# The transposes of the attention probabilities on 113 instead of 128 partitions and columns, in a Swin block on 8 cores

## The chip, the cores and the metric

The kernel runs on the 8 cores of one Trainium2 chip. Each core computes 4 of the 32 images with the same program; the cores exchange nothing. The metric is the device time of the slowest core, in microseconds (us).

## The reference, cut to what matters

The input is a batch of 32 images of 56 x 56 pixels with 128 channels. A 3 x 3 depthwise convolution is followed by one shifted-window transformer block: windows of 7 x 7 pixels (49 tokens), shifted by 3, 8 heads of 16 channels, then an MLP with 512 hidden channels.

```python
x = conv3x3_depthwise(x, kernel_without_centre) + x
y = roll(layernorm(x) * norm1_w + norm1_b, (-3, -3))
q, k, v = qkv of the 64 windows per image, 49 tokens, 8 heads of 16
attn = softmax(q @ k.T * 16 ** -0.5 + bias + mask)       # 49 x 49 per head
x = x + roll(proj(attn @ v), (3, 3))
x = x + fc2(gelu(fc1(layernorm(x) * norm2_w + norm2_b)))
```

## The kernel before, in words

The program is written by engine, with semaphores set by hand. The unit of work is a strip: one row of 8 windows, 7 x 56 = 392 tokens, with the channels on the 128 partitions. A core has 4 images x 8 strips = 32 strips. Each engine runs a loop over steps `t`, and in a step a list of operations written out by hand, each on a strip of its own age: the software pipeline is some 5 strips deep. The last strip of an image needs 504 columns of convolution instead of 392, as its rows come from two places.

**Scores.** TensorE multiplies q by k for each of 8 windows, 4 groups of channels (two heads each) and 2 windows of a pair (line 879), 49 queries by 2 x 49 keys. The two windows of a pair lie one above the other in PSUM: queries of the even window on partitions 0 to 48, those of the odd one on 64 to 112. Partitions 49 to 63 and 113 to 127 hold no query. VectorE adds bias and mask (L723, `add_table`), takes maxima (L728, L732); GpSimd subtracts them (L348, L353), ScalarE takes exponentials (L473, L479), VectorE sums and inverts (L739, L744, L749, L754), and GpSimd writes the probabilities (L360 for groups 0 and 1, L365 for groups 2 and 3) into `prob`, 64 columns for the 49 keys of a head; columns 49 to 63 are zero.

**Transposes.** `transposes` (L889) turns one pair of windows and one group: 128 partitions of queries by 2 x 64 columns of keys become 128 partitions of keys by 128 columns of queries in PSUM. `prob` is the stationary operand, which a weight load puts into the array, and the identity `ident` is the moving operand. A strip has 4 groups x 4 pairs = 16 transposes. `transposes_0` and `transposes_1` (the first 8) stand ahead of the scores of the next strip in TensorE's list, `transposes_2` behind them as the last item of the step, and `transposes_3` as the first item of the next step. ScalarE copies the results to SBUF (L483 `copy_prob_t_0` for groups 0 and 1, L489 `copy_prob_t_1` for groups 2 and 3); it reads 49 of each 64 columns of queries:

```python
act.activation(prob_t[:, 2:4, :, :, :].rearrange("p g n e k -> p (g n e) k"),
               two_banks("transposes_1").rearrange("p g (n k) -> p (g n) k", k=64)[:, :, 0:N],
               ACT.Copy).then_inc(pt_ready[1], 1)
```

Then `prob_by_v` (L970) multiplies by v, and the projection (L976), the residual (L761), the second layer norm (L980, L984) and the MLP follow.

**Order around the change.** TensorE's list of a step, with the age of the strip left out: transposes_3, fc1_2 (L1006, L1007, L1009), fc1_0 (L989 to L991), fc1_1 (L997 to L999), fc1_3 (L1015 to L1017), prob_by_v (L970), product_v (L922), projection (L976), product_q and product_k (L906 to L914), centre_2 (L980), centre_1 (L897), fc2_0 (L1024), variance_2 (L984), fc2_1 (L1028), variance_1 (L901), fc2_2 (L1031), fc2_3 (L1035), transposes_0, transposes_1, scores (L879), transposes_2. `fc1_1` writes the PSUM bank that group 2 of the transposes was in, so it waits for `pt_ready[1]`, that is for L489. `fc1_2` waits before its third product (L1009) for GpSimd's low part of z (L370). `transposes_0` waits for L360, `transposes_2` for L365. VectorE's `residual_2` (L772), `normalise_1` (L708) and the tap ahead of L723 (L660) stand in this order before `add_table`.

ScalarE's list of a step: log_1 (L438), copy_k_odd (L461), root_1 (L442), high_2 (L511), copy_prob_t_0 (L483), the load of the Gelu table (L538), copy_prob_t_1 (L489), gelu_2, high_1 (L446), gelu_0, gelu_1, gelu_3, attention (L495), the load of the log and exp table (L541), copy_v_even, exponentials_0, copy_q, square_2, exponentials_1, copy_k_even, square_1, log_2, root_2.

In the prologue L844 makes the hidden features of the relative bias (2 partitions), and L864 multiplies the weights of fc1 by a vector, one moving column for 128 columns of weights. An fp32 matmul leaves two records in the trace, a transpose one.

Of the kernel before, what the change touches and what calls it, by code (L numbers as in the profile page):

```python
# [20 lines left out]
N = WS * WS  # L21
# [2 lines left out]
FIRST_EDGE = 2  # L24
WARMERS, SPARE, IDLE_BANK = 16, 7, 6
GROUPS = C // 32
HID = 4 * C
HB = HID // C
REL = 2 * WS - 1
# [23 lines left out]
def build(nc, x, columns, pairs, qkv_centre, win_mask, late, rel_rows, out):  # L53
    with ExitStack() as ctx:
        def sb(name, shape, dt=F32):
            return ctx.enter_context(nc.sbuf_tensor(name, shape, dt))
# [7 lines left out]
        qkv_centre_sb = sb("qkv_centre_sb", [C, 3 * C + C])  # L64
        late_sb = sb("late_sb", [C, C + 2 * HID + C])
        wmask = sb("wmask", [C, 2, PAIRS, N])

        def column(name, n=0):
            return columns_sb[:, AT[name].start + n:AT[name].start + n + 1]

        qkv_raw, centre = qkv_centre_sb[:, 0:3 * C], qkv_centre_sb[:, 3 * C:]
        wproj, fc1_raw = late_sb[:, 0:C], late_sb[:, C:C + HID]
        wfc2 = late_sb[:, C + HID:C + 2 * HID].rearrange("p (n c) -> p n c", n=HB)
        ident = late_sb[:, C + 2 * HID:]
        ln1_w, ln1_b, ln2_w, ln2_b = column("norm1_w"), column("norm1_b"), column("norm2_w"), column("norm2_b")
# [8 lines left out]
        wqk_r = sb("wqk_r", [C, 2, 2 * C], F32R)  # L84
        wfc1 = sb("wfc1", [C, HID])
        wfc1_r = sb("wfc1_r", [C, 2, HID], F32R)
# [15 lines left out]
        bias_q = sb("bias_q", [C, N, HEADS])  # L102
        table = sb("table", [C, 2, GROUPS, PAIRS * 2 * N])

# [9 lines left out]
        q = sb("q", [C, 2, TOK + 64 - N])  # L114
        k = sb("k", [C, 2, PER, 2, N])
        v = sb("v", [C, VS, PER, C])
        soft = sb("soft", [C, SOFTS, GROUPS, PAIRS * 2 * N])
        neg_max = sb("neg_max", [C, GROUPS * PAIRS * 2])
        den = sb("den", [C, GROUPS * PAIRS * 2])
        inv_den = sb("inv_den", [C, GROUPS * PAIRS * 2])  # L120
        prob = sb("prob", [C, 2, GROUPS * PAIRS * 2, 64])
        prob_t = sb("prob_t", [C, GROUPS, PAIRS, 2, N])
# [709 lines left out]
        def _(pe):  # L832
# [10 lines left out]
            for n in range(2):  # L843
                ins = pe.matmul(ps_s[:, 0, n * 256:n * 256 + REL * REL], w1_sb[:, n * C:(n + 1) * C], feat[:, 0, :],  # L844
                                start=True, stop=True)
# [3 lines left out]
            for n in range(3):  # L849
                ins = pe.matmul(ps_s[:, 2, n:n + 1], qkv_raw[:, n * C:(n + 1) * C], ln1_b, start=True, stop=True)  # L850
            ins.then_inc(bias_mm, 1)
            pe.wait_ge(hidden_ready, 1)
            for r, (r0, r1) in enumerate(((0, C), (C, REL * REL))):
                for n in range(2):
                    ins = pe.matmul(ps_s[0:r1 - r0, 1, r * HEADS:(r + 1) * HEADS], hidden[:, n, r0:r1], w2_sb[:, n, :],
                                    start=n == 0, stop=n == 1)
# [28 lines left out]
            def transposes(n, g, to):  # L885

                for p in range(PAIRS):
                    m = (g * PAIRS + p) * 2
                    ins = pe.transpose(to[:, p * 128:(p + 1) * 128],  # L889
                                       prob[:, n % 2, m:m + 2, :].rearrange("q e k -> q (e k)"), ident)  # L890
                return ins

            def centre_1(n):
# [45 lines left out]
            def transposes_0(n):  # L939
                if n == 0:  # L940
                    pe.wait_ge(set_consts, 3)
                    pe.wait_ge(biases_ready, 1)
                pe.wait_ge(prob_ready[0], n + 1)
                after(pe, lnv2_ready, n)
                transposes(n, 0, ps_all[:, BANK["transposes_0"] + 0, :]).then_inc(pt_mm[0], 1)

            def transposes_1(n):
                if n == 0:
                    pe.wait_ge(set_consts, 3)
                    pe.wait_ge(biases_ready, 1)  # L950
                transposes(n, 1, ps_all[:, BANK["transposes_0"] + 1, :]).then_inc(pt_mm[1], 1)

            def transposes_2(n):
                if n == 0:
                    pe.wait_ge(set_consts, 3)
                    pe.wait_ge(biases_ready, 1)
                pe.wait_ge(prob_ready[1], n + 1)
                after(pe, y_ready, n + 3)
                after(pe, out_ready, n - 1)
                transposes(n, 2, ps_all[:, BANK["transposes_1"] + 0, :]).then_inc(pt_mm[2], 1)  # L960
# [166 lines left out]
```

## Time and profile before

| what | us |
|---|---|
| median of 3 runs | 510.88 |
| lowest and highest | 510.7, 511.35 |
| the profiled execution, its own time | 511.2 |
| its span on the slowest core (core 1) | 509.4 |
| spans of the other cores | 507.7 to 508.4 |
| TensorE, VectorE, ScalarE, GpSimd busy | 487.3, 460.9, 456.7, 312.6 |

The span runs from the first to the last instruction of the slowest core; the rest of the execution's time lies around it. The granted clock of TensorE was 0.98 of full speed on average and 1.00 in the steady state. Busy time is the union of an engine's records. Matmul records are long, as each holds the way through the array, so that two neighbours overlap: a busy TensorE can still be one that waits. PE is TensorE's matmuls and PEld its weight loads, DVE is VectorE, ACT ScalarE, POOL GpSimd. L889 is line 889 of the kernel. In a view in order of time, neighbouring records of one line stand as one row with their count; the first number is the start and the second the time from the first record's start to the last one's end.

### The profile page before, as it was taken

The numbers are of one execution on the slowest core, as the hardware profiler recorded it, in microseconds if no ns is written. First come the engines' busy times: TensorE is split into PE (matmuls) and PEld (weight loads), VectorE is DVE, ScalarE is ACT, GpSimd is POOL, SyncE is SP. The second block draws the span as 40 slices with busy tenths as digits, with TensorE's granted clock in tenths as the row PEclk, the third lists the DMA queues.
The fourth block names the chain that finished last, engine by engine and source line by source line (L and its number), as shares of the span: only waits on it lengthen the run. The fifth ranks groups of instructions, "written<-read, shape, count | busy, mean of one in ns | idle before, by whom it ended". The sixth has DMA issues, their size and how long they took to land.

```text
span 509.4 us, 15827 instructions; the slowest of 8 cores (507.7 to 509.4 us)
## 1 busy us (share of the span) xinstructions
PE 487.3 (96%) x6888; PEld 363.4 (71%) x6888; DVE 460.9 (90%) x679; ACT 456.7 (90%) x750; POOL 312.6 (61%) x208
## 2 busy tenths in 40 slices
PE   7876899999999999999999999999999999999886
PEld 7665577777777777777777777777777777777653
DVE  6898899999999999999999999999999999986621
ACT  3425999999999999999999999999999999999974
POOL 4136777666766676666766676667666676665530
PEclk9687999999999999999999999999999999999999
DMA  7350122222221122222211221222211220000000
GB/s 184 100 185 6 58 93 77 63 79 80 78 76 31 69 91 65 77 79 78 79 62 38 76 93 62 78 79 79 77 50 49 79 91 1 19 19 18 17 17 33
DMA packets 18692, 34.21 MB, mean 67 GB/s; under 512 B 1803, under 2 KB 16830, under 8 KB 18622
## 3 DMA queue, kind: packets, MB, share of 16 engines
q1 hardware_dynamic: 18622, 33.19, 20.4%
q8 instruction: 55, 0.90, 0.7%
q14 instruction: 15, 0.12, 0.1%
HBM read 26.68 MB, written 6.43 MB: 65 GB/s over the span
## 4 chain that ended last, share of the span: by engine, by line
PE 75%; DVE 15%; issue 3%; POOL 3%; DMA 1%; ACT 1%; POOLq 0%; SPq 0%; ACTq 0%; DVEq 0%
PE ps_all L889 11%; PE ps_all L879 5%; PE ps_all L922 5%; DVE acc L660 5%; PE ps_all L976 4%; PE ps_all L970 4%; PE ps_all L1024 4%; PE ps_all L901 3%; PE ps_all L897 3%; PE ps_all L980 3%; PE ps_all L984 3%; PE ps_all L1035 3%; PE ps_all L1028 3%; PE ps_all L1031 3%; PE ps_all L997 2%
## 5 line engine op out<-in xcount | busy, mean ns | idle before, releaser
L660 DVE SCALAR_TENSOR_TENSOR acc<-x_in,columns_sb,acc 128x392 f32<-128x392 f32 (+1 forms) x192 | 133.6, 696 | 1.5
L360 POOL TENSOR_TENSOR prob<-soft,inv_den 128x784 f32<-128x784 f32 x32 | 56.7, 1771 | 74.5 <-DVE inv_den L744 74.5
L344 POOL TENSOR_TENSOR y_r<-y,y_r 128x392 fp32r<-128x392 f32 x32 | 33.9, 1061 | 77.9 <-ACT y_r L446 77.9
L889 PE MATMUL ps_all<-late_sb,prob 128*128 128x128 f32 x512 | 70.0, 281 | 2.8 <-POOL prob L360 1.5
L889 PEld LDWEIGHTS ps_all<-late_sb,prob 128*128 128x128 f32 x512 | 58.4, 143 | 19.3 <-issue 6.9
L365 POOL TENSOR_TENSOR prob<-soft,inv_den 128x784 f32<-128x784 f32 x32 | 55.4, 1731 | 13.8 <-DVE inv_den L754 13.8
L723 DVE TENSOR_TENSOR soft<-ps_all,table 128x1568 f32<-128x1568 f32 x32 | 57.3, 1789 | 5.5 <-PE ps_all L879 3.5
L348 POOL TENSOR_TENSOR soft<-soft,neg_max 128x784 f32<-128x784 f32 x32 | 58.0, 1814 | 4.1 <-DVE neg_max L728 4.1
L353 POOL TENSOR_TENSOR soft<-soft,neg_max 128x784 f32<-128x784 f32 x32 | 57.5, 1798 | 0.0
L370 POOL TENSOR_TENSOR z_r<-z,z_r 128x392 fp32r<-128x392 f32 x32 | 42.1, 1316 | 10.7 <-ACT z_r L511 10.7
L541 ACT ACT_TABLE_LOAD x32 | 41.1, 1283 | 0.6
L538 ACT ACT_TABLE_LOAD x32 | 41.1, 1283 | 0.6
L657 DVE SCALAR_TENSOR_TENSOR acc<-x_in,columns_sb 128x392 f32<-128x392 f32 (+1 forms) x32 | 37.5, 1172 | 0.7 <-DMA x_in<-in_x 0.7
L922 PE MATMUL ps_all<-wv,y 128*49 128x64 f32 x1024 | 36.1, 224 | 1.9 <-DVE y L708 1.8
L922 PEld LDWEIGHTS ps_all<-wv,y 128*49 128x49 f32 x1024 | 31.3, 126 | 4.4 <-DVE y L708 2.4
L879 PE MATMUL ps_all<-k,q 32*49 32x98 f32 (+1 forms) x2048 | 33.6, 255 | 0.4 <-ACT k L461 0.4
L483 ACT ACTIVATE prob_t<-ps_all 128x784 f32<-128x784 f32 x32 | 26.4, 825 | 7.4 <-PE ps_all L889 7.4
L739 DVE TENSOR_REDUCE den<-soft 128x16 f32<-128x784 f32 x32 | 31.0, 970 | 2.0 <-ACT soft L473 1.0
L901 PE MATMUL ps_all<-sq,mean_w 128*128 128x392 f32 x64 | 27.7, 516 | 5.2 <-ACT sq L434 5.2
L761 DVE SCALAR_TENSOR_TENSOR x<-ps_all,b_proj,x 128x392 f32<-128x392 f32 x32 | 20.0, 625 | 14.0 <-PE ps_all L976 13.8
L749 DVE TENSOR_REDUCE den<-soft 128x16 f32<-128x784 f32 x32 | 30.8, 964 | 1.2 <-ACT soft L479 1.2
L970 PEld LDWEIGHTS ps_all<-prob_t,v 128*32 128x32 f32 x2048 | 25.1, 110 | 9.3 <-issue 8.0
(147 smaller groups left out, 1331.5 us busy)
## 6 DMA issues: line engine op xcount, KB each, us to landing
x_in<-in_x SPq DMA_DIRECT2D x28, 756.0 KB, 4.8
out_y<-y_out SPq DMA_DIRECT2D x32, 196.0 KB, 1.9
x_in<-in_x SPq DMA_DIRECT2D x4, 924.0 KB, 5.2
late_sb<-in_late SPq DMA_DIRECT2D x1, 640.0 KB, 5.3
qkv_centre_sb<-in_qkv_centre SPq DMA_DIRECT2D x1, 256.0 KB, 7.2
wmask<-in_win_mask SPq DMA_DIRECT2D x1, 196.0 KB, 11.0
bias_q<-rel_rows SPq DMA_DIRECT2D x7, 10.7 KB
bias_q<-bias_q SPq DMA_DIRECT2D x1, 75.0 KB
```

The costliest lines, as they stand in the source:

```text
L348: pool.tensor_tensor(half_of_soft(n, 0), half_of_soft(n, 0), per_row(neg_max, 0), ALU.add)\
L353: pool.tensor_tensor(half_of_soft(n, 1), half_of_soft(n, 1), per_row(neg_max, 1), ALU.add)\
L360: pool.tensor_tensor(prob[:, n % 2, 0 * ROWS_H:1 * ROWS_H, 0:N], half_of_soft(n, 0), per_row(inv_den, 0), ALU.mult).then_inc(prob_ready[0], 1)
L365: pool.tensor_tensor(prob[:, n % 2, 1 * ROWS_H:2 * ROWS_H, 0:N], half_of_soft(n, 1), per_row(inv_den, 1), ALU.mult).then_inc(prob_ready[1], 1)
L370: pool.tensor_tensor(z_r[:, 1, :], z[:], z_r[:, 0, :].bitcast(F32), ALU.subtract).then_inc(z_lo, 1)
L660: return dve.scalar_tensor_tensor(out=sums, in0=src(dy, dx), scalar=scale, in1=sums, op0=ALU.mult, op1=ALU.add)
L723: dve.tensor_tensor(soft[:, n % SOFTS, :, :], all_scores(), table[:, int(n % PER == PER - 1), :, :], ALU.add).then_inc(biased, 1)
L879: ins = pe.matmul(ps_s[64 * e:64 * e + queries, g, p * 2 * N:(p + 1) * 2 * N], q[at, n % 2, w * N:w * N + queries], k[at, n % 2, w, :, :]. ...
L889: ins = pe.transpose(to[:, p * 128:(p + 1) * 128], prob[:, n % 2, m:m + 2, :].rearrange("q e k -> q (e k)"), ident)
L901: pe.matmul(ps("variance_1"), mean_w[:], sq1[:], start=True, stop=True).then_inc(var1_mm, 1)
L922: ins = pe.matmul(bank("product_v")[64 * h:64 * h + N, w * 64:(w + 1) * 64], y[:, w * N:(w + 1) * N], wv[:, h, :], start=True, stop=True)
L970: ins = pe.matmul(bank("prob_by_v")[32 * g:32 * g + 32, w * N:(w + 1) * N], v[:, n % VS, w, 32 * g:32 * g + 32], prob_t[:, g, w // 2, w % ...
```

## The change

One constant is added, `QUERIES` = 64 + 49 = 113, the partitions up to the last query of the odd window. Each transpose then reads 113 partitions of `prob` and multiplies by a 113 x 113 identity: the stationary operand has 113 partitions by 128 columns, the moving one 113 partitions by 113 columns, and of each 128 columns in PSUM the last 15 are no longer written. The number, order, semaphores and PSUM addresses of the transposes stay.

```diff
+QUERIES = 64 + N
...
                 for p in range(PAIRS):
                     m = (g * PAIRS + p) * 2
-                    ins = pe.transpose(to[:, p * 128:(p + 1) * 128],
-                                       prob[:, n % 2, m:m + 2, :].rearrange("q e k -> q (e k)"), ident)
+                    ins = pe.transpose(to[:, p * 128:p * 128 + QUERIES],
+                                       prob[0:QUERIES, n % 2, m:m + 2, :].rearrange("q e k -> q (e k)"),
+                                       ident[0:QUERIES, 0:QUERIES])
                 return ins
```

## Rows read from the trace of the kernel before

In the row of windows the columns are the stretch, its length, and then the busy time (and instructions) of PE, PEld, DVE, ACT and POOL, the granted clock, DMA's share and GB/s.

**Rows 1.** The page: busy time, and the chain that ended last by line.

```profile
PE 487.3 (96%) x6888; PEld 363.4 (71%) x6888; DVE 460.9 (90%) x679; ACT 456.7 (90%) x750; POOL 312.6 (61%) x208
...
PE ps_all L889 11%; PE ps_all L879 5%; PE ps_all L922 5%; DVE acc L660 5%; PE ps_all L976 4%; PE ps_all L970 4%; PE ps_all L1024 4%; PE ps_all L901 3%; PE ps_all L897 3%; PE ps_all L980 3%; PE ps_all L984 3%; PE ps_all L1035 3%; PE ps_all L1028 3%; PE ps_all L1031 3%; PE ps_all L997 2%
```

**Rows 2.** Busy time in one steady step: its length, then each engine.

```profile
245.48:259.83 14.35, 14.35 (x215) 10.76 (x213) 14.08 (x20) 14.01 (x24) 9.43 (x7) 1.00 0.23 70
```

**Rows 3.** TensorE in order of time, one steady step: start, length, line.

```profile
245.32 1.04 PE L889 MATMUL ps_all<-late_sb,prob 128*128 128x128 f32 x8
246.28 1.03 PE L879 MATMUL ps_all<-k,q 32*49 32x98 f32 x64
247.25 1.09 PE L889 MATMUL ps_all<-late_sb,prob 128*128 128x128 f32 x8
...
249.07 0.34 PE L991 MATMUL ps_all<-z_r,wfc_r 128*128 128x392 f32 x1
249.41 0.45 PE L997 MATMUL ps_all<-z_r,wfc_r 128*128 128x392 f32 x1
...
259.66 1.04 PE L889 MATMUL ps_all<-late_sb,prob 128*128 128x128 f32 x8
```

**Rows 4.** Who waited for whom over the run: us, times, longest.

```profile
PEld ps_all L997 <- ACT prob_t L489: 8.4, 26, 0.5
...
ACT prob_t L483 <- PE ps_all L889: 7.4, 31, 1.1
...
ACT prob_t L489 <- PE ps_all L889: 2.6, 1, 2.6
```

**Rows 5.** ScalarE in order of time, same step; in brackets the idle before.

```profile
246.39 0.82 ACT L483 ACTIVATE prob_t<-ps_all 128x784 f32<-128x784 f32 x1 [0.19 <-PE ps_all L889]
...
248.53 0.83 ACT L489 ACTIVATE prob_t<-ps_all 128x784 f32<-128x784 f32 x1
```

**Rows 6.** Line L889, the transposes: duration in ns, min/median/max.

```profile
L889 PEld LDWEIGHTS ps_all<-late_sb,prob x512: 137/140/231, 42.7 to 489.6; 128*128 128x128 f32 x171
L889 PE MATMUL ps_all<-late_sb,prob x512: 272/273/475, 42.8 to 489.7; 128*128 128x128 f32 x171
```

**Rows 7.** The chain that ended last, around an image's last strip.

```profile
216.66 1.86 POOL prob L365
...
218.56 1.09 PE ps_all L889 x8
...
220.02 0.42 PE ps_all L1009
...
230.47 0.66 PE ps_all L1035 x2
```

**Rows 8.** TensorE in order of time: fp32 products of 1 and of 49 columns.

```profile
26.80 1.05 PE L864 MATMUL ps_all<-columns_sb,late_sb 128*128 128x1 f32 x8
...
250.68 0.92 PE L970 MATMUL ps_all<-prob_t,v 128*32 128x49 f32 x64
```

**Rows 9.** Line L864, products with one moving column: ns, min/median/max.

```profile
L864 PEld LDWEIGHTS ps_all<-columns_sb,late_sb x8: 186/192/192, 26.8 to 27.6; 128*128 128x128 f32 x8
L864 PE MATMUL ps_all<-columns_sb,late_sb x8: 250/250/271, 26.8 to 27.6; 128*128 128x1 f32 x8
```

**Rows 10.** Weight loads by line and shape: busy us, mean ns.

```profile
L844 PEld LDWEIGHTS ps_all<-feat,pairs_sb 2*128 2x128 f32 x4 | 0.6, 184 | 0.8 <-issue 0.8
```

**Rows 11.** VectorE in order of time, ahead of the table's addition L723.

```profile
246.06 0.56 DVE L708 TENSOR_TENSOR y<-ps_all,rstd 128x392 f32<-128x392 f32 x1
246.53 0.73 DVE L660 SCALAR_TENSOR_TENSOR acc<-x_in,columns_sb,acc 128x392 f32<-128x392 f32 x1
247.35 1.79 DVE L723 TENSOR_TENSOR soft<-ps_all,table 128x1568 f32<-128x1568 f32 x1
```

**Rows 12.** Weight loads in order of time, strip 1's second 8 transposes.

```profile
60.11 0.86 PEld L889 LDWEIGHTS ps_all<-late_sb,prob 128*128 128x128 f32 x8 [0.24 <-POOL prob L365]
```

**Rows 13.** TensorE in order of time, strip 0's first 8 transposes.

```profile
42.77 1.94 PE L889 MATMUL ps_all<-late_sb,prob 128*128 128x128 f32 x8 [0.73 <-POOL prob L360]
```

## The prediction

> **What bounds the kernel now.** I read the page first: TensorE is busy 96% of the span, VectorE and ScalarE 90% each, and the changed line, L889, alone makes up 11% of the chain that ended last [rows 1]. That reads as if every transpose were on the path. Next the windows. In the steady state a step (one strip) lasts 14.35 us; TensorE is busy through all of it, VectorE for 14.08 and ScalarE for 14.01 [rows 2]. So TensorE leads with the other two close behind, and a gain on it can be swallowed quickly.
>
> A busy TensorE row says little about stalls, as each matmul record has a long tail. So I went through one step in order of time. The first 8 transposes (groups 0 and 1) start at 245.32, the scores at 246.28, the second 8 (groups 2 and 3) at 247.25 [rows 3]. Records of fp32r matmuls start 0.18 apart there: L991 starts at 249.07, so L997 could stream at 249.25. It starts at 249.41, and its record is 0.45 long where L991's is 0.34, so it streams at about 249.52: **a stall of 0.26 us in each step**. The view of waits says for what: L997 waits for the copy of the probabilities on ScalarE, L489, 26 times [rows 4]. On ScalarE that copy is the last of a packed row: copy L483 starts at 246.39, a table load follows, and copy L489 starts at 248.53 and lasts 0.83 [rows 5]. And L483 had been waiting for the first 8 transposes, which end at 245.32 + 1.04 = 246.36; it does so in 31 of 32 steps [rows 3 to 5].
>
> The loop that sets the period is therefore: end of the first 8 transposes (246.36), 3.16 us of ScalarE and the handover until L997 streams (249.52), then TensorE without a stall up to the end of the next first 8 transposes (259.66 + 1.04 = 260.70). 3.16 + 11.18 = 14.34. **The second 8 transposes lie beside the ScalarE row, not in the loop.**
>
> **What one transpose gains.** The change keeps 512 transposes and 512 weight loads. The probabilities are the stationary operand: still 128 columns, on 113 partitions. The identity is the moving operand: 113 columns for 128. Nothing else is added, moved or made to wait; the columns of PSUM left unwritten are read by nobody. So the question is which operand paces a transpose. Eight take 1.04 us, the last of them 0.27, so they start (1.04 − 0.27) / 7 = 0.110 us apart [rows 3, 6].
>
> For the moving side: two fp32 records of 392 columns fill 0.66 of the chain, 0.33 each, 0.84 ns a column [rows 7]. 128 columns at 0.84 make 108 ns, and 110 is seen. For the weight side: fp32 products with one moving column, where nothing but the load of 128 columns is left, start (1.05 − 0.25) / 7 = 0.114 apart [rows 8]. Both sides fit, so the pace alone does not decide it. Two rows do. The load record of a transpose is 137 ns at the least and 140 in the median; that of the fp32 products is 192 [rows 6, 9]. If those 192 hold 110 ns of loading and 80 of latency, a transpose's load is about 60 ns long and hidden. And a record that has to wait for its weights shows it: with one column it lasts 250 ns, though it streams next to nothing; a transpose lasts 273 in the median and none less than 272, though the first of each group follows a matmul of 0.33 us and has had time enough for its load [rows 6, 9]. I therefore take the moving side as the pace: 15 columns less at 0.84 ns give **12.5 ns per transpose**. The bounds: nothing, if the load paces it; 12.9 ns, if the whole 110 scale with the columns. The 15 partitions less I cost at nothing: a load from 2 partitions lasts 184 ns, one from 128 192 [rows 9, 10].
>
> A rule speaks against the change. The Trainium skill, "TensorE: Matmul & The Clock Gate", section "LDWEIGHTS (loading the stationary operand)", has a load last its columns divided by 1.2 per ns, whatever the partitions; that is 107 ns for 128 columns, which this change leaves at 128. By that rule the pace would stay at 110 ns and the sum would be nothing. The trace agrees for the fp32 products and, by the shorter record, seems not to for transposes.
>
> **The sum.** In a steady step the first 8 transposes end 8 × 12.5 = 100 ns earlier; the ScalarE row starts 100 ns earlier and L997 with it: period 14.25. The second 8 also end 100 ns earlier, but L997 still waits for L489, so its stall grows from 0.26 to 0.36: worth nothing. VectorE must follow. Its L723 starts at 247.35, when the scores are there, while the tap before it ends at 246.53 + 0.73 = 247.26; an instruction that nothing holds starts 0.09 before the end of its neighbour (246.06 + 0.56 against 246.53), so L723 could have come at 247.17 [rows 11]. That is 0.18 to spare, less a handover, and 0.10 is needed. ScalarE idles 0.19 ahead of L483 [rows 5], which covers 0.10.
>
> Not every step pays. In the step with the last strip of an image the taps work on 504 columns instead of 392, and the chain leaves TensorE for VectorE and GpSimd: POOL L365 ends at 218.52, the second 8 transposes start at 218.56 and L1009, 0.42 for the usual 0.18, comes 0.24 late [rows 7]. Between scores and L1009 a shorter transpose changes nothing. There are 4 such steps. Strip 1 is alike: its second 8 wait for POOL L365 and start at 60.11 [rows 12]. In strip 0 the transposes run at half the pace, 8 in 1.94, and L489 waits 2.6 for the second 8 there, once in the run [rows 4, 13], so all 16 lie on the path, and 15 columns are worth 25 ns each: 0.40. That leaves 32 − 1 − 1 − 4 = 26 strips at 0.10. The drain keeps the same loop.
>
> 26 × 0.10 + 0.40 = **3.0 us**. The profiled execution took 511.2 (span 509.4 and 1.8 around it), so 508.2; it lay 0.3 above the median of the runs, 510.88, so **507.9**. If other details shift two or three steps, it is 507.4 to 508.4.
>
> **The rivals.**
> *The load paces the transposes.* For it: 0.114 for a bare load of 128 columns, next to 0.110; against it the 140 ns record. It gives 510.9, at most 0.3 either way. In effect the change would not do what it says. It is also the skill's rule above. Chance 0.20.
> *VectorE takes over.* It is busy 14.08 of 14.35 and some of the rest are handovers. If only 0.05 of a step can be given up, the gain is 26 × 0.05 + 0.4 = 1.7: 509.2. For it: the next engine is 2% away; against it: the 0.18 ahead of L723 is a wait for TensorE and shrinks with the change. Chance 0.08.
> *Every transpose pays,* as the page's 11% suggests: 512 × 12.5 ns = 6.4, 504.5. Against it stands the stall at L997, in nearly every step. Chance 0.05.
> *Slower: the load is no longer hidden,* because an odd count of columns, or a partition count that is no multiple of 32, makes the load wait for the stream. Then a transpose costs 94 + 3 + 60 = 157 ns for 110; the first 8 of a step lose 0.38 at once, the second 8 eat the 0.26 stall and lose 0.12: 0.5 × 26 + some 1 for the others = 14, 525. Any pace above 110 ns decides for it. Against it: products of 49 columns, odd as well, keep the pace: 64 of them, four side by side, take 0.92 with a tail of some 0.2 [rows 8], 45 ns for each four, where the columns alone make 41. Nothing in the trace has 113 partitions. Chance 0.06.
>
> **How the numbers follow.** The forecast has 0.61. It, VectorE's case and the one of all transposes make it faster: 0.74. A measurement of this kernel can tell some 0.2%, 1.0 us, from no change; the load's case lies within it: 0.20. Slower: 0.06. The range runs from 507.0, the forecast's end with a little of the full gain, to 511.1, the load's case: with VectorE's case that is 0.89. It can't be cut to 0.8, as leaving out the load's case would leave 0.69.
>
> **What would show it.** Right: 8 transposes in 0.26 + 7 × 0.097 = 0.94 us, load records still near 140, L997's wait for L489 grown by 0.1, three steps in 42.75 rather than 43.05, ScalarE still waiting ahead of L483. The pace falls but the step stays: look for VectorE without idle time. Transposes still 0.110 apart: the load's case. Step down by 0.2: the stall at L997 was not a stall. Load records starting after the previous stream: the slower case.

## The result and the profile after

The changed kernel takes 509.25 us in the median, the kernel before 511.06 beside it on the same chip: a ratio of **0.9964** (0.9950 to 0.9978). It is faster by 1.8 us, 0.36%, where 3.0 were forecast; 509.25 lies in the range, 1.35 above the forecast. It is also the number that the rival "VectorE takes over" gave (509.2), so the total alone doesn't say which of them held; the steps below do. Two of the six executions took 526.4 and 569.8 with some cores at a lower granted clock; here and below the medians count such executions, the ratios and the means of the cores leave them out. The profiled execution took 509.18 with a span of 507.4 on core 1, against 511.2 and 509.4, on core 1 too. On the other cores the span is 504.9 to 507.3, where it was 507.7 to 508.4: before, seven cores lay within 0.7, now the eight are spread over 2.5.

The page of the changed kernel, busy time and the chain by line:

```profile
PE 480.9 (95%) x6888; PEld 356.9 (70%) x6888; DVE 462.5 (91%) x679; ACT 457.0 (90%) x750; POOL 312.2 (62%) x208
...
PE ps_all L924 5%; ACT L539 5%; PE ps_all L972 5%; PE ps_all L978 4%; DVE acc L661 4%; PE ps_all L890 4%; ACT prob_t L490 3%; PE ps_all L903 3%; PE ps_all L899 3%; PE ps_all L1026 3%; PE ps_all L982 3%; PE ps_all L986 3%; PE ps_all L1037 3%; ACT prob_t L484 3%; PE ps_all L1030 3%
```

Lines behind the changed ones have moved on by one or two: L889 is L890 now, L483 and L489 are L484 and L490, L879 is L880, L997 is L999, L970 is L972, L723 is L724. In the chain the transposes fell from 11% [rows 1] to 4%, and ScalarE's row (L484, the table load L539, L490) came in. Yet the path itself is the same in both kernels, as the experiments e1 and e2 below show; what differs is the size of the stall. In e1, with the stall as small as before, the chain stays on TensorE and the transposes have 9% of it; in e2, with the larger stall and the old period, ScalarE has 12%. A chain that follows a busy TensorE back can pass over a small stall.

The transposes themselves, by their line (minimum, median and maximum in ns):

```profile
L890 PEld LDWEIGHTS ps_all<-late_sb,prob x512: 137/140/231, 42.6 to 487.6; 113*128 113x128 f32 x171
L890 PE MATMUL ps_all<-late_sb,prob x512: 257/260/448, 42.6 to 487.7; 113*128 113x113 f32 x171
```

The loads are as long as before and the matmuls 13 ns shorter in the median (273 to 260) [rows 6]. TensorE in order of time, one steady step:

```profile
244.84 0.94 PE L890 MATMUL ps_all<-late_sb,prob 113*128 113x113 f32 x8
...
248.40 0.34 PE L993 MATMUL ps_all<-z_r,wfc_r 128*128 128x392 f32 x1
248.83 0.45 PE L999 MATMUL ps_all<-z_r,wfc_r 128*128 128x392 f32 x1
```

Eight transposes take 0.94 for 1.04 [rows 3], and L999 streams at 248.94 (248.83 and the 0.11 by which its record is longer) where it could at 248.58: by the reckoning of the prediction the stall is 0.36, as forecast. The waits of core 1 (us, times, longest):

```profile
PEld ps_all L999 <- ACT prob_t L490: 10.6, 26, 0.5
```

This wait was 8.4 us in 26 steps [rows 4]: it grew by 2.2, 0.085 in each. The chain of waits through one steady step, in order of time:

```profile
245.00 0.79 PE ps_all L890 x8
...
245.81 0.83 ACT prob_t L484
...
246.65 1.28 ACT L539
...
247.95 0.84 ACT prob_t L490
248.78 0.04 issue
248.83 0.45 PE ps_all L999
...
250.17 0.85 PE ps_all L972 x64
251.02 1.03 PE ps_all L924 x32
...
259.25 0.79 PE ps_all L890 x8
```

This is the loop of the forecast, now plain to see: first 8 transposes, ScalarE's row, L999, TensorE up to the next first 8, 14.25 from 245.00 to 259.25. The window of such a step, with the columns of [rows 2]:

```profile
244.95:259.20 14.25, 14.16 (x215) 10.57 (x214) 14.08 (x21) 14.02 (x24) 9.43 (x7) 1.00 0.21 71
```

VectorE and ScalarE are as busy as before, in a step shorter by 0.10. At an image's last strip the chain now runs over GpSimd alone, from L366 to the low part of z (L371) and L1011; before, it had passed from GpSimd over the second 8 transposes to L1009 [rows 7]. The wait of L1011 for L371 grew from 2.2 to 2.6 us over the run, and these steps are no shorter (14.96 in both kernels). The chain there:

```profile
216.27 1.85 POOL prob L366
218.12 1.44 POOL z_r L371
219.56 0.04 issue
219.61 0.45 PE ps_all L1011
```

**Where the rest went.** The start of the table's addition marks the strips. Of the kernel before, on core 1, strips 0 to 3 and strip 30 (start, length):

```profile
31.27 1.78 DVE L723 TENSOR_TENSOR soft<-ps_all,table 128x1568 f32<-128x1568 f32 x1
46.34 1.79 DVE L723 TENSOR_TENSOR soft<-ps_all,table 128x1568 f32<-128x1568 f32 x1 [1.51 <-PE ps_all L879]
60.40 1.78 DVE L723 TENSOR_TENSOR soft<-ps_all,table 128x1568 f32<-128x1568 f32 x1
74.57 1.79 DVE L723 TENSOR_TENSOR soft<-ps_all,table 128x1568 f32<-128x1568 f32 x1
...
463.15 1.79 DVE L723 TENSOR_TENSOR soft<-ps_all,table 128x1568 f32<-128x1568 f32 x1 [0.74 <-PE ps_all L879]
```

The same of the changed kernel:

```profile
31.09 1.78 DVE L724 TENSOR_TENSOR soft<-ps_all,table 128x1568 f32<-128x1568 f32 x1
45.95 1.79 DVE L724 TENSOR_TENSOR soft<-ps_all,table 128x1568 f32<-128x1568 f32 x1
60.95 1.78 DVE L724 TENSOR_TENSOR soft<-ps_all,table 128x1568 f32<-128x1568 f32 x1
74.98 1.79 DVE L724 TENSOR_TENSOR soft<-ps_all,table 128x1568 f32<-128x1568 f32 x1
...
461.31 1.79 DVE L724 TENSOR_TENSOR soft<-ps_all,table 128x1568 f32<-128x1568 f32 x1 [0.64 <-PE ps_all L880]
```

From strip 3 to strip 30 it is 388.58 before and 386.33 now, 2.25 less. From strip 30 to the end of the span it is 46.25 and 46.09, 0.16 less. On the other cores the two are 2.2 to 2.5 and 0.1 to 0.3: **2.3 to 2.7 us are gained in every core, 2.5 on average**. The start of strip 3 is 0.41 later: strip 1 comes 0.21 sooner after strip 0 (14.86 for 15.07), strip 2 comes 0.94 later after strip 1 (15.00 for 14.06), strip 3 again 0.14 sooner. 0.18 were ahead of strip 0. The sum is 2.0, the difference of the two spans.

The windows from 45 to 60 us tell why. Of the kernel before, cores 0 and 1 (the seventh number is the granted clock):

```profile
45.00:60.00 15.00, 12.05 (x220) 8.22 (x205) 14.37 (x21) 12.29 (x20) 9.62 (x7) 1.00 0.17 54
...
45.00:60.00 15.00, 12.16 (x256) 8.59 (x240) 12.39 (x19) 11.31 (x19) 9.19 (x6) 0.90 0.17 54
```

Of the changed kernel, cores 0, 1 and 3:

```profile
45.00:60.00 15.00, 12.46 (x200) 9.01 (x192) 13.62 (x20) 10.91 (x19) 8.09 (x6) 0.78 0.18 54
...
45.00:60.00 15.00, 12.52 (x213) 9.10 (x204) 13.73 (x20) 10.54 (x19) 7.88 (x6) 0.76 0.16 53
...
45.00:60.00 15.00, 11.99 (x203) 8.32 (x203) 14.70 (x20) 12.55 (x20) 9.83 (x7) 0.97 0.18 54
```

TensorE waits 4.2 us for ScalarE's square (L903 for L435) up to 40.6 on core 1, and 1.9 to 4.2 on the others, and there the granted clock falls to 0.50 (1.2 GHz). The same wait stands in the kernel before, 2.8 to 4.2 us by core, and the clock falls there too. But it was back at 1.00 (2.4 GHz) by 45 to 47 us on most cores, and seven of eight show 0.95 to 1.00 in this window. Now five of eight (0, 1, 2, 5, 7) show 0.76 to 0.78, as it is back at 52 only, and it is these whose strip 3 starts at 74.4 to 75.0 rather than at 72.6 to 73.4. From strip 1 to strip 2 these five take 14.8 to 15.1 us, the other three 13.9 to 14.1, and the cores of the kernel before 13.4 to 14.1. The chain of core 1 runs there at half the pace:

```profile
42.59 1.74 PE ps_all L890 x8
44.33 1.51 PE ps_all L880 x64
45.84 1.71 PE ps_all L890 x8
...
47.58 0.83 ACT prob_t L490
...
48.45 1.53 PE ps_all L972 x64
49.99 1.88 PE ps_all L924 x32
```

The same two products in the kernel before, core 1, in order of time:

```profile
49.04 0.92 PE L970 MATMUL ps_all<-prob_t,v 128*32 128x49 f32 x64 [0.91 <-ACT prob_t L489]
49.89 1.10 PE L922 MATMUL ps_all<-wv,y 128*49 128x64 f32 x32
```

Shorter transposes did come in strip 0: 1.74 for 1.94 [rows 13]. But L972 and L924 behind them, which ran at full pace before, take 1.53 and 1.88 here. Whether the shorter transposes are the reason, or the clock of one execution is chance, one trace can't say; the executions of all runs can (below, "Strip 0 alone"). The time of a run is that of the slowest of eight cores, so one late core is enough.

### The profile page after: what moved, and what is told of

Same layout as the page of the kernel before. It is cut to its first block, busy times and chain, and to the rows that moved or that the text cites. A ratio compares the mean times of both kernels' runs of the same rounds, so it can differ in the third digit from the quotient of the medians.

```text
span 507.4 us, 15827 instructions; the slowest of 8 cores (504.9 to 507.4 us)
## 1 busy us (share of the span) xinstructions
PE 480.9 (95%) x6888; PEld 356.9 (70%) x6888; DVE 462.5 (91%) x679; ACT 457.0 (90%) x750; POOL 312.2 (62%) x208
## 4 chain that ended last, share of the span: by engine, by line
PE 59%; DVE 16%; ACT 14%; POOL 4%; issue 4%; DMA 1%; SPq 0%; POOLq 0%; ACTq 0%; DVEq 0%
PE ps_all L924 5%; ACT L539 5%; PE ps_all L972 5%; PE ps_all L978 4%; DVE acc L661 4%; PE ps_all L890 4%; ACT prob_t L490 3%; PE ps_all L903 3%; PE ps_all L899 3%; PE ps_all L1026 3%; PE ps_all L982 3%; PE ps_all L986 3%; PE ps_all L1037 3%; ACT prob_t L484 3%; PE ps_all L1030 3%
## 5 line engine op out<-in xcount | busy, mean ns | idle before, releaser
L890 PEld LDWEIGHTS ps_all<-late_sb,prob 113*128 113x128 f32 x512 | 53.5, 143 | 19.9 <-issue 6.7
L890 PE MATMUL ps_all<-late_sb,prob 113*128 113x113 f32 x512 | 63.4, 268 | 3.1 <-POOL prob L366 1.8
L366 POOL TENSOR_TENSOR prob<-soft,inv_den 128x784 f32<-128x784 f32 x32 | 55.4, 1731 | 13.8 <-DVE inv_den L755 13.8
L724 DVE TENSOR_TENSOR soft<-ps_all,table 128x1568 f32<-128x1568 f32 x32 | 57.3, 1790 | 1.9 <-PE ps_all L880 1.8
L371 POOL TENSOR_TENSOR z_r<-z,z_r 128x392 fp32r<-128x392 f32 x32 | 42.4, 1324 | 10.6 <-ACT z_r L512 10.6
L924 PE MATMUL ps_all<-wv,y 128*49 128x64 f32 x1024 | 36.5, 226 | 1.7 <-DVE y L709 1.6
L924 PEld LDWEIGHTS ps_all<-wv,y 128*49 128x49 f32 x1024 | 31.7, 127 | 4.3 <-DVE y L709 2.2
L880 PE MATMUL ps_all<-k,q 32*49 32x98 f32 (+1 forms) x2048 | 33.6, 255 | 0.4 <-ACT k L462 0.4
L903 PE MATMUL ps_all<-sq,mean_w 128*128 128x392 f32 x64 | 28.1, 522 | 5.7 <-ACT sq L435 5.7
L762 DVE SCALAR_TENSOR_TENSOR x<-ps_all,b_proj,x 128x392 f32<-128x392 f32 x32 | 20.0, 625 | 14.3 <-PE ps_all L978 14.1
L972 PEld LDWEIGHTS ps_all<-prob_t,v 128*32 128x32 f32 x2048 | 25.7, 112 | 9.3 <-issue 8.0
L972 PE MATMUL ps_all<-prob_t,v 128*32 128x49 f32 x2048 | 30.1, 211 | 0.9 <-ACT prob_t L490 0.9
## 6 DMA issues: line engine op xcount, KB each, us to landing
bias_q<-rel_rows SPq DMA_DIRECT2D x7, 10.7 KB
```

The costliest lines, as they stand in the source:

```text
L366: pool.tensor_tensor(prob[:, n % 2, 1 * ROWS_H:2 * ROWS_H, 0:N], half_of_soft(n, 1), per_row(inv_den, 1), ALU.mult).then_inc(prob_ready[1], 1)
L371: pool.tensor_tensor(z_r[:, 1, :], z[:], z_r[:, 0, :].bitcast(F32), ALU.subtract).then_inc(z_lo, 1)
L724: dve.tensor_tensor(soft[:, n % SOFTS, :, :], all_scores(), table[:, int(n % PER == PER - 1), :, :], ALU.add).then_inc(biased, 1)
L890: ins = pe.transpose(to[:, p * 128:p * 128 + QUERIES], prob[0:QUERIES, n % 2, m:m + 2, :].rearrange("q e k -> q (e k)"), ident[0:QUERIES, ...
L903: pe.matmul(ps("variance_1"), mean_w[:], sq1[:], start=True, stop=True).then_inc(var1_mm, 1)
L924: ins = pe.matmul(bank("product_v")[64 * h:64 * h + N, w * 64:(w + 1) * 64], y[:, w * N:(w + 1) * N], wv[:, h, :], start=True, stop=True)
```

## The experiments

**Theory 1** is the prediction with its term for strip 0 replaced: each transpose 12.5 ns shorter by its moving side, the first 8 of a strip alone in the loop, 2.5 us; and in strip 0 nothing gained, or some lost, because TensorE's clock comes back later on some core. The rivals are named with each experiment. The comparisons are with the kernel before on the same chip, its medians 510.88 to 511.19. "Mean of the cores" is the mean span of all eight cores over the executions, 508.25 for the kernel before; it moves less by chance than the slowest core does. Diffs are against the changed kernel, and "..." marks what is cut.

**Which half pays.** Groups 2 and 3 back at 128, groups 0 and 1 left at 113 (e1; the diff), and the reverse (e2, with `g >= 2`):

```diff
-                    ins = pe.transpose(to[:, p * 128:p * 128 + QUERIES],
-                                       prob[0:QUERIES, n % 2, m:m + 2, :].rearrange("q e k -> q (e k)"),
-                                       ident[0:QUERIES, 0:QUERIES])
+                    rows = QUERIES if g < 2 else C
+                    ins = pe.transpose(to[:, p * 128:p * 128 + rows],
+                                       prob[0:rows, n % 2, m:m + 2, :].rearrange("q e k -> q (e k)"),
+                                       ident[0:rows, 0:rows])
```

> The changed kernel, with groups 2 and 3 (the second 8 transposes of a strip) back at 128 columns. My theory (only the first 8 transposes of a strip lie in the loop that sets the period): steady steps stay at 14.25 us as with the whole change, and L999's wait for L490 goes back from some 0.36 to 0.26 a step. Rival (each transpose counts alike): 14.30. The total is within 0.2% of the changed kernel, near 509.3.

> The changed kernel, with groups 0 and 1 (the first 8 transposes of a strip) back at 128 columns. My theory: steady steps at 14.35 us as before the change, the wait ahead of L999 at 0.36, total within 0.1% of the kernel before (511). Rival (each transpose counts alike): 14.30 and 509.5 to 510.

e1: 509.15, ratio 0.996 (0.9946 to 0.9974), steady step 14.24. e2: 511.14, ratio 1.0001 (0.9992 to 1.001), step 14.34. TensorE waits for L490 8.1 us over the run in e1, close to the kernel before (8.4), and 10.7 in e2, as the changed kernel does (10.6). Half of the change gives all of it, the other half nothing. The second 8 lie beside ScalarE's row: the step of the argument on which the factor of two hung is shown.

**Which operand paces.** The kernel before with 113 columns of the *stationary* operand (the keys of both windows) on 128 partitions, and the identity left at 128 columns. The copies and the product with v work on 113 partitions; what is left out is keys that are zero.

```diff
-QUERIES = 64 + N
+KEYS = 64 + N
...
-                    ins = pe.transpose(to[:, p * 128:p * 128 + QUERIES],
-                                       prob[0:QUERIES, n % 2, m:m + 2, :].rearrange("q e k -> q (e k)"),
-                                       ident[0:QUERIES, 0:QUERIES])
+                    ins = pe.transpose(to[0:KEYS, p * 128:(p + 1) * 128],
+                                       prob[:, n % 2, m:m + 2, :].rearrange("q e k -> q (e k)")[:, 0:KEYS], ident)
...
```

> The kernel before, with the other operand made narrower: the weight load of each transpose takes 113 of the 128 key columns, on all 128 partitions, and the identity stays 128 x 128; the copies and the product by v then use 113 partitions. If the moving side paces the transposes: still 0.109 us apart, load records some 6 ns shorter, steady steps 14.35, total 511 within 0.2%. If the load paced them: 0.097 apart, steps of 14.25.

511.45, ratio 0.9999 (0.9989 to 1.001), step 14.35. Its transposes by their line:

```profile
L890 PEld LDWEIGHTS ps_all<-late_sb,prob x512: 173/178/313, 42.5 to 489.6; 128*113 128x113 f32 x171
L890 PE MATMUL ps_all<-late_sb,prob x512: 272/273/555, 42.6 to 489.8; 128*113 128x128 f32 x171
```

Fewer columns made the load *longer*, 178 ns for 140, where 6 ns less were expected, and the matmuls stayed at 272 and 273. So this is the stronger reading: a load longer by 38 ns costs nothing, so the load is hidden and does not pace the transposes. That leaves the moving side, and the pace scales with its columns: 0.110 us for 128 and 0.097 for 113 ((0.94 − 0.26) / 7), 0.86 ns a column in both. But the change takes away 15 partitions together with 15 columns, and the two were not tried apart.

**Strip 0 alone.** e4 leaves strip 0 at 128 and all others at 113; e12 is the reverse, strip 0 alone at 113 (`n == 0`). The rest of the edit is that of e1.

```diff
+                    rows = QUERIES if n > 0 else C
```

> The changed kernel, with 128 columns for the 16 transposes of strip 0 alone. Theory 1 (the gain of the steady state is 2.6 us, and a good part of it was lost on the slowest core because the shorter work of TensorE at strip 0 lets its granted clock return later, at 52 to 54 us instead of 45 to 48): the clock returns as before the change on most cores, mean clock 0.983 on most of them, slowest core's span 505.5 to 506.5, total 507.5 to 508.3. Theory 2 (when the clock returns is a matter of where the engine's idle time happens to fall in an execution, and the change has no part in it): the same mix of cores at 0.973 to 0.983 as with the whole change, total 509.2 plus at most 0.3.

> The kernel before with 113 columns for the 16 transposes of strip 0 alone. Theory 1 (shorter transposes of strip 0 let TensorE's clock come back later): steady steps 14.35, the mean core's span 0.3 to 1 us above that of the kernel before, total 511.2 to 512. Theory 2 (they have no part in the clock): total as before or up to 0.4 below it, 510.5 to 511.1.

e4: 508.46, ratio 0.9945 (0.993 to 0.996), mean of the cores 505.5, where the whole change has 506.1 over 11 executions. e12: 511.84, ratio 1.0008 (0.9998 to 1.0017), mean of the cores 508.56 for 508.25. With strip 0 wide the kernel is faster by 0.6 to 0.8, with strip 0 narrow alone slower by 0.3 to 0.8. Both point to the same place, against the 0.40 that the prediction gave strip 0 as a gain. The interval of e12's ratio holds 1, and e4 has five executions, so on the times alone this rests on the two together. (e4 was expected at 507.5 to 508.3 with a mean clock of 0.983 on most cores; in its profiled execution four of eight have it.)

The record of every core in every execution says more. A mean granted clock lower by 0.007 is some 7 us more at half clock (estimate: 0.007 x 507 / 0.5). The cores with a mean of 0.976 or less, by the width of the first 8 transposes of strip 0:

| first 8 of strip 0 | run | cores at 0.976 or less |
|---|---|---|
| 128 columns | kernel before, on three chips | 37 of 448 (8%) |
| 128 | e2 (second 8 narrow) | 11 of 88 (12%) |
| 128 | e4 (all but strip 0 narrow) | 3 of 40 (8%) |
| 128 | e8 | 7 of 56 (12%) |
| 113 | changed kernel | 31 of 88 (35%) |
| 113 | e1 (second 8 wide) | 13 of 32 (41%) |
| 113 | e12 (strip 0 alone narrow) | 29 of 88 (33%) |
| 113 | e11 (below) | 30 of 96 (31%) |
| 113 | e7 (below) | 5 of 32 (16%) |

So the late clock is not the chance of one execution: **it goes with the width of the first 8 transposes of strip 0**. It stays a matter of odds. Some cores of the kernel before have it too, and one execution of the changed kernel has it on no core.

**The change again,** on the chip of the next runs, for its spread.

> The changed kernel again, beside the three others of this call. 509.2 within 0.3, steady steps of 14.25 us, and on most cores a granted clock that comes back only after 52 us.

509.02, executions from 507.47 to 509.36, ratio 0.9958 (0.9945 to 0.9971). The profiled one is that of 507.47, and against the expectation the clock is back early on every core in it (0.94 to 1.00 in the window from 45 to 60): mean clock 0.980 to 0.983 and spans of 504.8 to 505.7 on all eight cores. The same program gives 1.6 us less when no core is late. Over the 88 core spans of the 11 executions the 28 with a mean clock of 0.982 or more are 505.3 long on average, the other 60 are 506.4.

**The clock held up by filler.** Matmuls into a bank that nobody reads, as the kernel has in its prologue already (`warm`). e5 puts 14 ahead of `variance_1` of strip 2, into the hole of 4.2 us; e6 does it on the kernel before. e9 and e10 add 23 more in the smaller holes of strips 0 to 3: 3 ahead of `variance_1` of strip 3, 4 and 5 ahead of `product_q` and `product_v` of strip 1, 3 each ahead of `transposes_0` of strips 0 and 1, 5 ahead of `prob_by_v` of strip 0.

```diff
             def variance_1(n):
+                if n == 2:
+                    warm(14)
```

> The changed kernel with 14 idle-bank matmuls (some 3.1 us at full clock) between the centring and the variance product of strip 2, where TensorE idles for 4.2 us at 36 to 40 us and its granted clock falls right after. Theory (the lost part of the gain is TensorE at half clock between 38 and 54 us): the clock stays at full or comes back earlier, spans of all cores come within 1 us of each other, slowest core at or under 505, total 506 to 507.2. Rival (that stretch is bound by VectorE, so that the clock there costs nothing): total unchanged, 509.2 within 0.3.

> The kernel before with the same 14 matmuls. With the clock taken out of the comparison on both sides, the difference to the changed kernel with them should be the 2.6 us of the steady state, plus at most 0.2 for strip 0 at full clock: total 508.7 to 510. If the change costs something outside the prologue as well, the difference stays under 2 us.

> The changed kernel with the 14 idle-bank matmuls of strip 2 and 23 more in the other gaps that TensorE has up to 58 us (5 ahead of the product for v of strip 1, 4 ahead of that for q of strip 1, 3 ahead of the first transposes of strips 0 and 1 each, 5 ahead of the product with v of strip 0, 3 ahead of the variance of strip 3). Theory (what spreads the cores is TensorE's clock in the prologue alone): all cores end near 503.5 to 504.5 with a mean clock of 0.985 or more, total 505.8 to 507. Rival (the fillers get in the way): total above 508.

> The kernel before with the same matmuls. With the clock held on both sides the difference to the changed kernel is the 2.5 us that strips 3 to 31 and the drain gained in every core's trace: total 508.3 to 509.5, and 2.2 to 2.8 above the run of the changed kernel with them.

| | before | changed | difference |
|---|---|---|---|
| no filler, median | 511.06 | 509.25 | 1.8 |
| 14 more | 510.23 (e6) | 507.99 (e5) | 2.24 |
| 37 more | 509.66 (e10) | 506.79 (e9) | 2.87 |

The 14 help (0.9944, 0.9932 to 0.9956, and 0.9987, 0.9978 to 0.9996), but in e5 the spans still reach from 503.5 to 507.4: the clock of some cores goes on falling around 47 to 52 us, and 507.99 is more than was expected. e6 lies 0.2 above its expected range and e10 too; their differences to the changed kernel's runs are 2.24 and 2.87, where 2.6 to 2.8 and 2.2 to 2.8 were expected. With 37 the clock holds. The window from 36 to 40 us of the changed kernel, core 1:

```profile
36.00:40.00 4.00, 0.35 (x2) 0.00 (x0) 3.90 (x5) 3.75 (x6) 3.54 (x3) 0.80 0.48 181
...
48.00:52.00 4.00, 3.55 (x97) 3.29 (x98) 4.00 (x5) 2.72 (x5) 3.10 (x3) 0.50 0.41 126
```

and of e9, core 5:

```profile
36.00:40.00 4.00, 3.47 (x30) 3.14 (x28) 3.90 (x5) 3.74 (x6) 3.54 (x3) 1.00 0.48 180
...
48.00:52.00 4.00, 4.00 (x98) 3.34 (x87) 3.43 (x6) 3.29 (x5) 3.46 (x2) 1.00 0.58 198
```

TensorE is busy for 3.47 us of four instead of 0.35, the clock stays at 1.00, and the eight cores of e9 end within 0.9 (504.1 to 505.0). **e9 is the fastest version: 0.9916 (0.9903 to 0.993) of the kernel before, 4.3 us less**, 2.5 less than the change alone. On the kernel before the same fillers give 1.4. With the clock held in both, the change is worth 2.87 by the medians and 2.7 by the means of the cores.

**Filling the stall.** The stall is 0.36 now, as shown above. I took 3 of the 8 windows of `product_v` from behind `prob_by_v` and put them ahead of L999 (e7; 1 of the 8 in e11), into another bank of PSUM, so that `variance_1` waits for the copies of v. Theory: TensorE has 0.3 less to do in the loop.

```diff
+            def product_v_early(n):
+                if n >= 2:
+                    pe.wait_ge(y_ready, n + 1)
+                    after(pe, biased, n)
+                    some_of_product_v(n, 0, EARLY)
...
+                on(product_v_early, t - 1)
```

> The changed kernel with three of the eight windows of the product for v moved ahead of L999, into the stall in which TensorE waits for the copy on ScalarE, and with that product in another PSUM bank from strip 2 on. Theory (the step is a loop over ScalarE's row and TensorE, with 0.36 of TensorE's time left empty): steady steps come down from 14.25 to 14.0 to 14.1, where ScalarE or VectorE binds, total 503.5 to 507. Rival (VectorE or ScalarE already binds at 14.25): no change of the steps.

518.09, ratio 1.0135 (1.0121 to 1.0149), steady step 14.50: **my expectation was wrong in sign.** TensorE, ScalarE and what follows in e7, core 6 (L494 is the copy, L1016 the former L999, L989 `prob_by_v`):

```profile
251.28 0.82 ACT L494 ACTIVATE prob_t<-ps_all 128x784 f32<-128x784 f32 x1
...
252.09 0.54 PE L928 MATMUL ps_all<-wv,y 128*49 128x64 f32 x12
...
252.56 0.44 PE L1016 MATMUL ps_all<-z_r,wfc_r 128*128 128x392 f32 x1
...
254.67 0.77 PE L928 MATMUL ps_all<-wv,y 128*49 128x64 f32 x20
254.81 0.54 ACT L500 ACTIVATE attn<-ps_all 128x392 f32<-128x392 f32 x1 [0.30 <-PE ps_all L989]
```

The copy ends at 252.10, and L1016 starts 0.46 later; in the changed kernel it is 0.05 (248.78 and 248.83 in the chain above). So 0.41 went into the loop, and what was taken out behind it is 0.29: the product lasts 0.74 (254.67 to 255.41) for 1.03. And ScalarE, whose row is full, waits 0.30 for `prob_by_v`, 32 times. One window instead of three (e11) separates the amount from the place:

> The changed kernel with one window of the product for v (0.16 us instead of 0.47) moved into the stall ahead of L999. With three windows the steady step went up to 14.50, as L999 came later and ScalarE, whose row is full, had to wait for the product with v. Theory (what fits into the stall costs nothing, and what is taken out behind it hardly helps, as the product for the variance follows ScalarE's square within 0.1 us): steps of 14.15 to 14.27, total within 1 us of the changed kernel. Rival (the order itself or the waits added for the other PSUM bank cost the time, not the amount moved): steps stay above 14.4, total over 514.

511.18, ratio 0.9999 (0.999 to 1.0009), steady step 14.285, and the step behind an image's edge 14.29 where it was 13.94. Missed again: 1.9 above the changed kernel, where at most 1 was expected. In order of time, core 2 of e11:

```profile
248.75 0.83 ACT L494 ACTIVATE prob_t<-ps_all 128x784 f32<-128x784 f32 x1
...
249.26 0.34 PE L1010 MATMUL ps_all<-z_r,wfc_r 128*128 128x392 f32 x1
...
249.53 0.32 PE L928 MATMUL ps_all<-wv,y 128*49 128x64 f32 x4
249.78 0.45 PE L1016 MATMUL ps_all<-z_r,wfc_r 128*128 128x392 f32 x1
```

Four small matmuls take 0.34 of TensorE's order (249.44, where the neighbour of L1010 would start, to 249.78), though the same four save only 0.11 in their old place (28 last 0.92 for 1.03). L1016 starts 0.20 behind the copy for 0.05: 0.15 lost, 0.11 gained, 0.04 a step, which is what the step shows. In this step the work cost 0.09 to enter (249.44 to 249.53) and some 0.12 to leave, counted with 0.032 for each of the four (1.03 / 32); the stall is narrower than it looks. For e7 the same sum gives 0.12 of the 0.25 seen; the rest fits ScalarE's wait, and was not measured by itself. Nor was the loss in the step behind the edge, which no longer makes up time.

## Why the prediction came out 1.2 us too high in its gain

- **12.5 ns per transpose, by the moving side:** right in size (273 to 260 in the record, 8 transposes in 0.94 as forecast, the step shorter by 0.10) and right against the load, as a longer one (e8) costs nothing. That it is the 15 columns and not the 15 partitions was not tested by itself. By the load's case (and the rule of the Trainium skill weighed there, "TensorE: Matmul & The Clock Gate", section "LDWEIGHTS (loading the stationary operand)") there would have been no gain; for these transposes the measurement decides against it.
- **Only the first 8 lie in the loop:** right (e1, e2), with the period 14.25 and the stall 0.36 as forecast, and the wait at L999 grown by 0.085, forecast 0.10.
- **26 strips at 0.10, 2.6:** measured 2.5, the drain with it. The edge steps pay nothing, as said (14.96 in both kernels).
- **VectorE follows:** right. It is busy 14.08 of 14.25. Its rival's total, 509.2, was met to 0.05, but by chance: its step would have been 14.30.
- **"15 columns are worth 25 ns each: 0.40" in strip 0:** this is the step that failed. The 0.2 of its first half can be seen (strip 1 comes 0.21 sooner), but the prediction held the clock of strip 0 for the same in both kernels. On five of eight cores it came back later; from strip 1 to strip 2 they take 14.8 to 15.1 us, where seven of the cores before take 13.4 to 13.9. On the slowest core, the one that counts, strip 3 starts 0.41 late. The term is −0.7 in the medians instead of +0.40 (1.8 of gain less 2.5). With the clock held by filler the change gives 2.7 to 2.9. That the width of strip 0's transposes does it is shown: e4 and e12 move the time by 0.3 to 0.8 us, and with the first 8 narrow 31 to 41% of the cores have the low mean clock (16% in e7), with them wide 8 to 12%. Why shorter transposes there bring the clock back later stays open.

The forecast's chance of 0.61 went to a case of two terms, and the prediction priced the second of them in one direction only.

## What to carry to other kernels

A tensor engine whose row is 96% busy can stall in every step, and the chain of the profile may pass over the stall. Take start to start distances, see which instruction comes late, and ask which half of a group of equal instructions lies ahead of that wait and which beside it. Where a prologue has holes, look at the granted clock of each core just behind them before pricing a saving there; less work in such a stretch can be worth less than nothing, and idle-bank matmuls in the holes (here 37: 2.5 us on the changed kernel, 1.4 on the one before) can be worth more than the change. A stall is not free room: other work put into it must enter and leave without delaying what ends it, and the engine behind it must have slack.

## What the runs showed of the hardware that I had not expected

A weight load of fp32 for a transpose lasts 140 ns with 128 columns and 178 with 113 (e8). 32 columns (L970) and 49 columns (L922) were 110 and 126 ns on average in the kernel before, so 113 lies near their line (estimate: 126 + 64 x 0.94 = 186) and 128 well below it. The Trainium skill, "TensorE: Matmul & The Clock Gate", section "Weight-path perf modes — Fast Weight Load (FWL) and DoubleRow", has a faster load only with the full 128 columns and only for types other than fp32; the first half fits these two numbers, the second does not for transposes, though it does for fp32 products (192 ns).

Whether the clock comes back at 46 or at 52 us differs from core to core and from one execution to the next of one program: 507.47 to 509.36 us for the same kernel.

Putting four small fp32 matmuls between two fp32r products cost about 0.1 us on entering and 0.1 on leaving (e11, one step), as much as eight shorter transposes save. Whether the type, the size or a load that is not hidden costs it was not tried.
